# Crossed tile pairs, 128x32 corners, and attention scores from 32 array rows of the heads' group

## The edit

Score matmuls of the two 8-wide attentions contract over the 32 rows of their own group, and two groups go in turns into two PSUM banks; `k_alone` and its eight multiplications a batch are gone. In the Newton loop the pairs of group 1 write the opposite half of PSUM (corner m to half 1 - m), both groups go in one burst of 16 matmuls, and ScalarE copies group 1 back in two half copies. In the value products the probabilities become the stationary operand in 128x32 pieces, with the 9 columns of values and ones moving; the outcome is already in rows, and the transposes of `oT` are gone. The products that begin the Newton loop and the last one of block 1 use 128x32 pieces as well (32 matmuls instead of 16 each). The score scale is folded into the weights with a minus sign, so a minimum gives the exponent's bias and the multiplication behind the reduction is gone. A few operands of 8 partitions are padded to 128. The tables of places and the period are new.

```diff
-PERIOD = 79.85700
+PERIOD = 74.58771
...
             pe.wait_ge(sem("newton_dve", s), at("newton_dve", s, 1))
-            for h in range(H):
-                _, _, p, m = heads(h)
-                mm = one(PS[s][m, 1, 16 * p:16 * p + HD + 1], e3T[:, p, m], v9[s][:, h, 0:HD + 1])
+            for p in range(PAIRS):
+                for r, q in enumerate(quarters):
+                    mm = one(PS[s][q, 1, 16 * p:16 * p + HD + 1], e3T[:, p, q], v9[s][:, 2 * p + r // 2])
...
             for k in range(NEWTON):
-                for g in range(2):
-                    if k:
-                        pe.wait_ge(sem("newton_act", s), at("newton_act", s, 4 * (k - 1) + g + 3))
-                        pe.wait_ge(sem("newton_dve", s), at("newton_dve", s, 4 * (k - 1) + g + 6))
-                    for i, p in enumerate(range(*GROUPS[g])):
-                        for m in halves:
-                            mm = one(PS[s][m, g, PW * i:PW * i + PW], ey[m, p, 0:M], ey[m, p])
...
+                if k:
+                    pe.wait_ge(sem("newton_act", s), at("newton_act", s, 4 * k))
+                    pe.wait_ge(sem("newton_dve", s), at("newton_dve", s, 4 * k + 3))
+                for i in range(4):
+                    for g in range(2):
+                        p = 4 * g + i
+                        for m in range(2):
+                            mm = one(PS[s][halves[m ^ g], g, PW * i:PW * i + PW], ey[halves[m], p, 0:M], ey[halves[m], p])
...
-            for h in range(H):
-                g, r, p, m = heads(h)
-                mm = one(PS[s][r, 1, 128 * g:128 * g + 128], w9[m, p], e1T[m, p])
+            for p in range(PAIRS):
+                for r in quarters:
+                    mm = one(PS[s][r, 1, 18 * p:18 * p + 18], e1T[:, p, r], w9[:, p].rearrange("p m e -> p (m e)"))
...
-            tail_turn(s, 1, 1)
-            yield "n.rows"
...
-            def scores(g):
+            def scores(pair):
+                groups = (2 * pair, 2 * pair + 1)
...
                 if masked:
-                    mmul(to, ident_bf[:], every(causal_bf[:], 4), start=True, stop=False, skip_group_check=True)
-                    mm = mmul(to, qc(s), k_alone(s, g), start=False, stop=True, skip_group_check=True)
+                    for t in to:
+                        mmul(t, ident_bf[:], every(causal_bf[:], 4), start=True, stop=False, skip_group_check=True)
+                    for t, g in zip(to, groups):
+                        mmul(t, qc(s)[quarters[g]], k4(s)[quarters[g]], start=False, stop=True, skip_group_check=True
+                             ).then_inc(sem("s_ps", s), 1)
                 else:
                     for j in range(TJ):
-                        mm = one(bank(s, b, 128 * j, 128), q4(s)[:, j], k_alone(s, g)[:, j])
+                        for g in groups:
+                            mm = one(bank(s, SCORE_BANK[g], 128 * j, 128), q4(s)[quarters[g], j], k4(s)[quarters[g], j])
...
             def values(g):
                 pe.wait_ge(sem("pT", s), at("pT", s, n_p + g + 1))
-                for i in range(TG):
-                    mm = one(PS[s][TW * i:TW * i + TW, g // 2, 128 * (g % 2):128 * (g % 2) + 128],
-                             v9[s][:, TJ * g + i], probsT(s, g)[:, i])
+                for i in range(TJ):
+                    for r in quarters:
+                        mm = one(PS[s][r, g // 2, 36 * (g % 2) + 9 * i:36 * (g % 2) + 9 * i + 9], probsT(s, g)[:, i, r],
+                                 v9[s][:, TJ * g + i])
...
-            tail_turn(s, n_att, 2 * n_att)
-            yield f"{a}.rows"
...
             for k in range(NEWTON):
-                for g in range(2):
-                    act.wait_ge(sem("newton_ps", s), at("newton_ps", s, 4 * k + g + 1))
-                    src, ps = pairs_of(g)
-                    copy(ss[:, ps], src).then_inc(sem("newton_act", s), 1)
+                act.wait_ge(sem("newton_ps", s), at("newton_ps", s, 2 * k + 1))
+                src, ps = pairs_of(0)
+                copy(ss[:, ps], src).then_inc(sem("newton_act", s), 1)
+                src, ps = pairs_of(1)
+                for m in range(2):
+                    ins = copy(ss[halves[m], ps], src[halves[1 - m]])
+                ins.then_inc(sem("newton_act", s), 1)
...
-            link(V.tensor_reduce(sm(s, "mx", 4 * g, 4), bank(s, b).rearrange("p (a b) -> p a b", a=4), AX, ALU.max))
-            V.tensor_scalar(sm(s, "nb", 4 * g, 4), sm(s, "mx", 4 * g, 4), -scale, None, ALU.mult).then_inc(sem("nb", s), 1)
+            V.tensor_reduce(sm(s, "nb", 4 * (n % 4), 4), bank(s, b).rearrange("p (a b) -> p a b", a=4), AX, ALU.min
+                            ).then_inc(sem("nb", s), 1)
...
-            for g in range(2):
-                V.tensor_scalar(k_alone(s, g), k4(s), w("gmask", g, 1), None, ALU.mult).then_inc(sem("a_k01", s), 1)
-                yield f"{a}.k{g}"
```

More of the change, by code:

```diff
@@ L64 @@
 BATCHES = B
-PERIOD = 79.85700
+PERIOD = 74.58771
 PLACES = {
     "sp": (
-        "n.xT 2.075  n.x 75.755  ",
-        "r1.ctxT 108.300  r1.ctx 108.360  rf.ln 267.370  ",
+        "n.xT 2.765  n.x 72.671  ",
+        "r1.ctxT 83.425  r1.ctx 83.485  rf.ln 233.799  ",
     ),
     "pe": (
[18 rows of a table removed]
[16 rows of a table added]
     ),
     "act": (
[11 rows of a table removed]
[11 rows of a table added]
     ),
     "pool": (
[4 rows of a table removed]
+        "n.lm0 26.914  n.lm1 45.054  n.out 94.547  ",
+        "r1.ctx 120.972  r1.out 150.323  rm.out 165.845  r2.xbo 194.598  r2.out 194.620  ry.stats 194.621  "
+        "ry.xbo 194.622  ry.p0 215.030  ry.p1 216.541  ry.p2 234.171  ry.p3 237.043  ry.out 248.329  "
+        "rf.out 262.075  ",
     ),
     "dve": (
[17 rows of a table removed]
[17 rows of a table added]
     ),
@@ L169, in build @@
         R = sb("row_weights", [128, NR])
-        b2s = sb("expert_b2", [EXPERTS, D])
+        b2s = sb("expert_b2", [128, D])
         F1 = sb("ffn_w1", [128, FF])
@@ L190, in build @@
         streams = (*lanes, NYS)
-        v9 = [sb(f"v9_{s}", [128, H, TW]) for s in streams]
-        w9 = sb("w9_2", [128, PAIRS, TW])
-        dropped = sb("dropped", [EXPERTS, EXPERTS, 128], BF16)
+        v9 = [sb(f"v9_{s}", [128, H, HD + 1]) for s in streams]
+        w9 = sb("w9_2", [128, PAIRS, 2, HD + 1])
+        dropped = sb("dropped", [128, EXPERTS, 128], BF16)
+        gT = lane("gateT", [128, 128])
+        nT = lane("not_gateT", [128, 128], BF16)
         xin = sb("x_in_rows_2", [128, D])
@@ L249, in _ @@
                 sp.dma_start(W[:], wpack).then_inc(weights_in, 16)
-                sp.dma_start(b2s[:], b2).then_inc(weights_in, 16)
+                sp.wait_ge(padded, 1)
+                sp.dma_start(b2s[0:EXPERTS], b2).then_inc(weights_in, 16)
                 sp.wait_ge(weights_in, 16 * 4)
@@ L268, in link @@
                     dve.wait_ge(steps, count[0])
-                for t in (*v9, w9):
+                for t in v9:
+                    nc.vector.memset(t[:, :, HD:HD + 1], 1.0)
+                link(nc.vector.memset(w9[:], 0.0))
+                for m in range(2):
+                    nc.vector.memset(w9[M * m:M * m + M, :, m, HD:HD + 1], 1.0)
+                for t in (*gT, *nT, dropped):
                     link(nc.vector.memset(t[:], 0.0))
-                    nc.vector.memset(t[:, :, HD:HD + 1], 1.0)
+                nc.vector.memset(b2s[:], 0.0).then_inc(padded, 1)
                 dve.wait_ge(rows_in, 16)
@@ L293, in _ @@
                     link(nc.vector.tensor_tensor(kaug[:, g], w("kpat"), w("kpos"), ALU.mult))
-                    link(nc.vector.tensor_scalar(kaug[:, g], kaug[:, g], w("x_rel", g, 1), 1.0 / SC8,
-                                                 ALU.mult, ALU.mult))
+                    link(nc.vector.tensor_scalar(kaug[:, g], kaug[:, g], w("x_rel", g, 1), None, ALU.mult))
+                for name, scale in (("n_q", SC8), ("x_q4", SC8), ("c_q", SC8), ("y_q", SC64), ("y_bq", SC64)):
+                    nc.vector.tensor_scalar(w(name), w(name), -scale, None, ALU.mult)
                 nc.vector.tensor_copy(ident_bf[:], ident)
-                nc.vector.tensor_scalar(dropped[:], W[0:EXPERTS, WCOL["ident"][0]:WCOL["ident"][0] + EXPERTS].unsqueeze(2)
+                nc.vector.tensor_scalar(dropped[0:EXPERTS], W[0:EXPERTS, WCOL["ident"][0]:WCOL["ident"][0] + EXPERTS].unsqueeze(2)
                                         .to_broadcast([EXPERTS, EXPERTS, 128]), -1e30, None, ALU.mult)
@@ L358, in build @@
         ss = sb("ss_2", [128, PAIRS, PW])
+        uy = sb("u_2", [128, PAIRS, HD])
         wz = sb("wz_2", [128, PAIRS, PW])
         small = [sb(f"small{s}", [128, 192]) for s in streams]
-        oT = [sb(f"oT{s}", [128, TG, 128]) for s in streams]
+        orow = lane("o_rows", [128, H, HD + 1])
         z = [sb(f"z{s}", [128, H, HD]) for s in streams]
@@ L388, in body @@
         o[k] for k in "x xT ctx ctxT mask out W R b2s F1 F2 kaug ident_bf causal_bf dropped w row ident".split())
```

(217 more changed lines are left out.)

43 lines of the change are left out of this document (15 added, 28 removed), and 94 rows, old and new, of the table PLACES.

## The program it belongs to

```python
# block 1: Nystrom attention, 16 heads of 8, 64 landmarks
kernel1 = softmax(einsum('bhnd,bhmd->bhnm', Q, K_l))       # 128 x 64
kernel2 = softmax(einsum('bhmd,bhkd->bhmk', Q_l, K_l))     # 64 x 64
kernel3 = softmax(einsum('bhmd,bhnd->bhmn', Q_l, K))       # 64 x 128
SV = matmul(matmul(kernel1, iterative_inv(kernel2)), matmul(kernel3, V))
# iterative_inv: 6 steps of V = 0.25 V (13 I - KV (15 I - KV (7 I - KV))), KV = K V

# block 2: cross attention, 16 heads of 8, relative bias per head
logits = einsum('bhqd,bhkd->bhqk', q, k) * 8 ** -0.5 + rel * w_rel
out = einsum('bhqk,bhkd->bhqd', softmax(logits), v)

# block 3: mixture of 8 experts (top 1), then causal self attention, 16 heads of 8
# block 4: cross attention with a key mask, 16 heads of 64, then a GELU feed-forward layer
```

## Baseline

| quantity | value |
|---|---|
| time, median of 3 | 2758.67 us (2755.54 to 2761.73) |
| time of the profiled execution | 2757.24 us |
| its span | 2755.4 us |
| TensorE matmul busy | 2552.7 us (93%) |
| TensorE weight load busy | 2080.8 us (76%) |
| VectorE busy | 2122.9 us (77%) |
| ScalarE busy | 1334.1 us (48%) |
| GpSimd busy | 594.1 us (22%) |
| chain that ended last, by engine | TensorE 70%, VectorE 21%, issue 3%, ScalarE 2%, GpSimd 2% |
| granted TensorE clock | 0.98 |

### One profiled run, no edit

One profiled execution on the slowest core, in us unless ns is written; L12 is line 12 of the kernel. 1 busy time (PEld: TensorE's weight loads), 2 busy tenths in 40 slices (PEclk: granted clock), 3 DMA queues, 4 the chain that ended last, 5 costly groups with the idle time before them and its releaser, 6 DMA issues.

```text
span 2755.4 us, 79744 instructions
## 1 busy us (share of the span) xinstructions
PE 2552.7 (93%) x32768; PEld 2080.8 (76%) x32768; DVE 2122.9 (77%) x6528; ACT 1334.1 (48%) x4773; POOL 594.1 (22%) x644
## 2 busy tenths in 40 slices
PE   6689999999999999999999999999999999999885
PEld 4578777777877777787777778787777777777763
DVE  3468878888887888888887888888888878888753
ACT  1345455554545555554555554455555455555431
POOL 0012222222222222222222222222222122222120
PEclk9899999999999999999999999999999999999996
DMA  6000000000000000000000000000000000000000
GB/s 250 6 7 4 8 7 7 7 8 8 4 8 7 7 7 8 8 4 8 6 8 7 8 4 7 8 6 8 7 8 4 8 8 6 8 7 7 4 3 2
DMA packets 29465, 34.71 MB, mean 13 GB/s; under 512 B 3240, under 2 KB 27824, under 8 KB 28464
## 3 DMA queue, kind: packets, MB, share of 16 engines
q1 hardware_dynamic: 29104, 29.62, 3.1%
HBM read 27.51 MB, written 2.10 MB: 11 GB/s over the span
## 4 chain that ended last, share of the span: by engine, by line
PE 70%; DVE 21%; issue 3%; ACT 2%; POOL 2%; POOLq 0%; DVEq 0%
PE ps L527 41%; PE ps L530 13%; PE ps L792 3%; DVE small L1321 3%; PE ps L876 3%; PE ps L922 2%; PE ps L714 2%; PE ps L809 2%; DVE k_alone_q_o L1348 1%; DVE qk_v L1315 1%; PE ps L870 1%; PE ps L936 1%; DVE small L1184 1%; DVE k L1214 1%; POOL probs L1128 1%
## 5 line engine op out<-in xcount | busy, mean ns | idle before, releaser
L1111 POOL TENSOR_TENSOR small<-small,weights 128x1 f32<-128x1 f32 x256 | 141.3, 552 | 1179.2 <-DVE small L1186 1179.2
L1321 DVE TENSOR_REDUCE small<-ps 128x4 f32<-128x512 f32 x384 | 263.3, 686 | 80.1 <-PE ps L876 48.1
L995 ACT COPY ss<-ps 128x288 f32<-128x288 f32 x384 | 154.1, 401 | 325.2 <-PE ps L527 315.4
L1026 ACT ACTIVATE probs<-ps,small 128x128 f32<-128x128 f32 x1024 | 292.4, 372 | 38.0 <-DVE small L1322 35.2
L1328 DVE COPY probsT<-ps 128x512 f32<-128x512 f32 x384 | 263.8, 687 | 45.1 <-PE ps L530 42.1
L1122 POOL TENSOR_SCALAR k_alone_q_o<-qk_v,weights 128x512 f32<-128x512 f32 x128 | 233.2, 1832 | 265.7 <-DVE qk_v L1339 209.9
L530 PE MATMUL ps<-weights,probs 128*128 128x128 f32 x1536 | 250.8, 285 | 14.8 <-POOL probs L1128 11.4
L527 PE MATMUL ps<-wz,ss 64*64 64x72 f32 x6144 | 246.2, 224 | 7.3 <-DVE wz L1278 5.0
L527 PE MATMUL ps<-ey 64*64 64x72 f32 x6144 | 242.8, 227 | 7.5 <-DVE ey L1286 6.9
L527 PEld LDWEIGHTS ps<-wz,ss 64*64 64x64 f32 x6144 | 211.0, 133 | 46.6 <-DVE wz L1278 22.0
L527 PEld LDWEIGHTS ps<-ey 64*64 64x64 f32 x6144 | 211.6, 133 | 42.4 <-issue 32.5
(11 more groups left out here) (199 smaller groups left out, 5558.7 us busy)
## 6 DMA issues: line engine op xcount, KB each, us to landing
weights<-in_wpack SPq DMA_DIRECT2D x1, 5703.5 KB
fc_B<-in_b SPq DMA_DIRECT2D x2, 2048.0 KB, 13.8
fc_A<-in_a SPq DMA_DIRECT2D x2, 2048.0 KB, 23.7
x_in_rows<-in_x SPq DMA_DIRECT2D x32, 64.0 KB, 1.8
x_in_T<-in_xT SPq DMA_DIRECT2D x32, 64.0 KB, 1.8
ctx_T<-in_ctxT SPq DMA_DIRECT2D x32, 64.0 KB, 2.0
ctx_rows<-in_ctx SPq DMA_DIRECT2D x32, 64.0 KB, 1.9
mask_i<-in_mask SPq DMA_DIRECT2D x32, 64.0 KB, 2.0
```

The costliest lines, as they stand in the source:

```text
L995: copy(ss[:, ps], src).then_inc(sem("newton_act", s), 1)
L1026: ins = nc.scalar.activation(probs(s, g)[:, j], bank(s, SCORE_BANK[g], 128 * j, 128), ACT.Exp, bias=sm(s, "nb", 4 * g + j, 1), scale=SC8)
L1111: nc.gpsimd.tensor_tensor(sm(s, out), sm(s, ve), w("mhalf"), ALU.pow).then_inc(sem(done, s), 1)
L1321: link(V.tensor_reduce(sm(s, "mx", 4 * g, 4), bank(s, b).rearrange("p (a b) -> p a b", a=4), AX, ALU.max))
```

## Forecast, written ahead of the run

TensorE was taken to bound the kernel throughout: 6.2 us a batch saved, 2.0 us added, net about 4.2 to 4.8 us, 135 to 155 us over 32 batches. That gave 2610 us, 8 times in 10 between 2555 and 2670 us.

## Timing with the edit

The edit saved 6.3% of the run time.

The changed kernel takes 2585.1 us (median of 4, 2576.24 to 2588.70) against 2757.47 us for the kernel before (median of 4, 2755.54 to 2761.73). The ratio is 0.9368, with a 95% interval of 0.934 to 0.9396: 172 us less, or 5.4 us for each of the 32 batches.

The account below looks back on a forecast made before the run.

Parts of the forecast that it names:

- TensorE bounds the kernel, so its time per batch decides: Whole kernel: TensorE, 93% busy with 70% of the chain that ended last, sets the time by its occupancy per batch.
- The 32-row scores save 1.7 us in block 2 and 1.7 us in the causal attention, the transposes 1.5 us: Scores and oT: row tiles save 1.7 us a batch in block 2, 1.7 causal; twelve dropped transposes save 1.5.
- Crossing takes at most a little over 0.1 us from each Newton burst, 1.3 us a batch: Newton bursts: 64-column weight handling dominates, so crossing saves little over 0.1 us in each of eleven, 1.3 us a batch.
- The values cost 2.0 us more, the two bursts that open and close block 1 come out even: Values: eight groups of 32 records, 0.6 us each, add 2.0 us a batch; block 1's two 64-record bursts add nothing.
- The strongest counter-case: Values and block 1 bursts: 0.034 us per 128x32 record adds 8 us a batch, about 2800 us; slower had chance 0.07.
- ScalarE's eleven more half copies lengthen the Newton chain, but ScalarE is only 48% busy: Newton chain: eleven more half copies a batch lengthen it, but ScalarE is only 48% busy; no cost was given.
- What VectorE gets back from the key copies and bias multiplications is mostly slack: VectorE: time freed from eight key copies shared with GpSimd and the bias multiplications is mostly slack; no size given.
- The sum: Whole kernel: 6.2 us saved and 2.0 us added, net about 4.2 to 4.8 us a batch, 135 to 155 us.

## Review

### Why the prediction was nearly right, for partly wrong reasons

The main cause of the measured outcome is that the Newton matmuls of block 1 rotate through all four corners of the array, which shortens each of their bursts (32 records, two for each float32 matmul) from 1.15 to 0.66 us. With the pairs back on two corners and all else as changed, even ScalarE's two copies of 64 partitions that bring group 1 back to its own halves, the kernel took 2672.2 us, with four corners 2585.1 us: 87 us of the 172. (With the scores on full rows as well the same step is 107 us, 2711.8 against 2604.9 us.) With all four corners in use, but two and then the other two, it took 2625.5 us in one run, so 40 of the 87 us belong to the order of the corners within a burst. The scores that read 32 rows are worth 20 us (2604.9 us without them), or 40 us if the corners are undone too, and everything else together 44 us, the distance from 2711.8 us to the kernel before at 2756.0 us. The 87 us compare kernels with the same copies. Corners and the half copies that they need were not undone together, so their joint worth is not measured; it may be less.

The forecast was 2610 us with a range of 2555 to 2670 us; the kernel took 2585.1 us. Its steps:

- *TensorE bounds the kernel, so its time per batch decides.* True of the kernel before. It stopped being true on the way: between 400 and 2400 us TensorE works 8.7 us less a batch, the batch takes 5.8 us less, and TensorE's share of the chain that ended last fell from 70% to 44%.
- *The 32-row scores save 1.7 us in block 2 and 1.7 us in the causal attention, the transposes 1.5 us.* The bursts bear it out. In the same 2000 us, 104.5 us in 24.7 batches became 62.6 us in 26.65 (4.2 to 2.35 us a batch), the causal ones went from 4.1 to 2.3 us, and the transposes had 2.0 us. (From start to next start, the measure that the forecast names, two causal records took 0.86 us before and four take 1.06 us now, which is 1.3 us a batch.) As time, the rows gave 20 us and not the 109 us of that sum. Part of the gap is the granted clock, 0.968 over the run with full rows and 0.951 with short ones.
- *Crossing takes at most a little over 0.1 us from each Newton burst, 1.3 us a batch.* This step failed, by a factor of four. The forecast took the handling of 64-column weights for a floor, because a burst with 8 columns was nearly as long as one with 72. But both of these bursts had only two corners in use. With four in rotation the burst fell from 1.15 to 0.66 us, 0.49 us in each of eleven bursts, 5.4 us a batch. With the same four corners used two at a time it was 0.96 us: the floor belongs to the corners in turn, not to the engine. The Trainium skill, "TensorEngine Tiling (Array Packing)", section Key Properties, says that different tiles can load weights and multiply in parallel. The bursts of 1.14, 0.96 and 0.66 us agree.
- *The values cost 2.0 us more, the two bursts that open and close block 1 come out even.* The first half failed too, by 1.9 us. The forecast priced a 128x32 record with 9 columns at 16 ns and added 0.1 us for each group, 0.6 us for each of eight; no row stood behind the 16 ns. Two groups of 32 records took 0.83 us together, 13 ns a record, and the values came out almost even: 83.5 us in 24.7 batches against 92.9 us in 26.65, 3.4 and 3.5 us a batch. The two bursts of block 1 went from 2.2 to 1.75 us a batch, a little better than even. The strongest counter-case, that such a record costs 34 ns and the kernel ends at 2800 us, is ruled out by that.
- *ScalarE's eleven more half copies lengthen the Newton chain, but ScalarE is only 48% busy.* The forecast put them at nothing, and this step failed too. The share of a whole run says nothing on a copy that stands in a chain. With one full copy in place of the two halves the kernel took 2512.7 us: the half copies cost 72 us, 2.3 us a batch. The Trainium skill, "TensorEngine Tiling (Array Packing)", section PSUM Bottleneck, says that tiling speeds up TensorE but not the way out of PSUM, and that after a fourfold speedup the copy may become the bottleneck. The 72 us agree, at bursts 1.7 times as fast.
- *What VectorE gets back from the key copies and bias multiplications is mostly slack.* Not shown: no run puts them back alone. VectorE's share of the chain went from 21% to 29%.
- *The sum.* The terms give 6.2 less 2.0, 4.2 us a batch; the 4.8 us at the upper end has no term behind it.

So the number was near by luck in good part. The forecast had 4.1 us a batch too little for the corners and 1.9 us too much for the values, and against that no price for what the other engines and the clock would take back: the time fell by 5.8 us a batch where TensorE's busy time fell by 8.7 us.

The order was not incidental. In the kernel before, in its old order, with both groups of a Newton product merged into one four-corner burst, the kernel was slower, 2903.3 us, with 168 us of 2000 us spent waiting for VectorE ahead of Newton bursts that were as short as they are now.

What stays open: the 44 us of the rest were not separated into transposes, key copies, bias multiplications, order and the half copies that count against them. Nor was the clock's part: the granted clock of 400 to 2400 us fell from 1.00 to 0.98, which is 40 of 2000 us or 1.5 us a batch of TensorE at full speed as an estimate from these two values, and that of 60 to 200 us, near the start, from 0.89 to 0.70. As the steady stretch saves 5.8 us a batch, 186 us over 32, and the kernel saved 172 us, some 14 us were lost at the ends.

### What to carry to other kernels

Where small float32 matmuls can reach all corners of the array, let them rotate over all of them, and do not only place them in different ones: here the order within the burst was worth 0.30 us of 0.96 us. Before such a burst is merged, ask what else the engine has to do while both of its inputs are made, and what puts the crossed results back: a copy of 64 partitions took as long as one of 128, and the half copies took 72 us of this gain. Once the bounding engine has idle time, a saved burst is worth less than its length, here about half for the corners and a fifth for the scores, so parts of a change have to be priced together.

### What was not expected of the hardware

- Records of 64x64 matmuls with 72 columns took 36 ns on two corners, 30 ns on four used two at a time, and 21 ns in rotation over four. 128x32 records with 9 columns took 13 ns in rotation over four.
- A ScalarE copy of 64 partitions by 288 took 393 ns, of 128 partitions 404 ns.
- The clock is granted less evenly in the changed kernel: between 400 and 2400 us 23 of 40 stretches of 50 us have 0.97, where before the whole stretch had 1.00. Two stretches of 5 us, one batch apart, lie between the levels of 1.2 and 2.4 GHz while TensorE is at work without a break, as it is in the 5 us before the first of them (changed kernel; length, then busy us and count of TensorE, its weight loads, VectorE, ScalarE and GpSimd, granted clock, DMA share, GB/s):

```profile
1000.00:1005.00 5.00, 5.00 (x100) 4.62 (x99) 3.89 (x18) 1.21 (x5) 1.40 (x2) 0.98 0.02 3
1005.00:1010.00 5.00, 5.00 (x106) 4.50 (x103) 1.77 (x7) 1.26 (x4) 0.00 (x0) 0.68 0.01 3
1010.00:1015.00 5.00, 4.33 (x26) 2.57 (x25) 3.95 (x13) 1.39 (x7) 1.62 (x3) 1.00 0.05 13
...
1080.00:1085.00 5.00, 5.00 (x114) 4.41 (x113) 1.64 (x5) 1.19 (x4) 0.00 (x0) 0.67 0.01 3
```

The same burst (`w,e1T`, 64 records; start and length in us) in such a piece and, two batches later, at a granted clock of 1.00. From start to next start it takes 0.99 and 0.67 us:

```profile
1005.60 1.06 PE L525 MATMUL ps<-w,e1T 128*32 128x18 f32 x64
1006.59 1.12 PE L525 MATMUL ps<-probsT,qk_v 128*64 128x64 f32 x16
...
1156.12 0.74 PE L525 MATMUL ps<-w,e1T 128*32 128x18 f32 x64
1156.79 0.69 PE L525 MATMUL ps<-probsT,qk_v 128*64 128x64 f32 x16
```

What brings these pieces about, no run here shows.
